# Reordering a period of an attention layer: matmuls grouped by format, one key split, row sums once a pair

### What does this kernel compute?

```python
q = _rope(q, cos_h, sin_h)                       # 16 heads of 64
k = _rope(k, cos_h, sin_h)                       # 4 heads of 64
k = jnp.repeat(k, rep, axis=1)                   # rep = 4
v = jnp.repeat(v, rep, axis=1)
attn = jax.nn.softmax(jnp.einsum('bhqd,bhkd->bhqk', q, k) * ATTN_SCALE, axis=-1)
out = jnp.einsum('bhqk,bhkd->bhqd', attn, v)
...
x = x + _layernorm(_L0_attn_ref(_layernorm(x), ...))
x = x + _layernorm(_L0_ffn_ref(_layernorm(x), ...))
```

### What does the change do?

Four things change in the attention stage. The order of TensorE's work in a period: a projection always stands between `scores_t` and `scores`, a turn always at the end behind `attend`, and the projection of the output before `attend`. The jobs: a projection in each period but every fourth, its turn a period later (two where that fourth lies between; the last one in the next batch), the transpose of x at the end of the batch before. The keys: Pool writes the rotated keys of every head twice, side by side, four transposes turn a key tile, and one ScalarE copy and one VectorE subtraction split it, in place of four each. The row sums: Pool adds all four key tiles of a pair, and TensorE sums the rows once for a pair. VectorE's queue follows the new order.

```diff
-    PREP = {(0, 1): ("x", 0), (0, 2): ("proj", 0), (1, 1): ("proj", 1), (1, 2): ("turn", 0),
-            ...
-            (14, 1): ("turn", 11)}
+    PROJ_AT = [r for r in range(PERIODS - 1) if r % 4 != 3]
+    TURN_AT = [r + 1 for r in PROJ_AT[:-1]] + [PERIODS]
...
+    prep_jobs = {(4 * g - 1, 1): ("max", g, 0) for g in range(ALL // 4)}
+    for c in range(1, NB):
+        first = (c - 1) * PERIODS
+        prep_jobs[first - 1, 2] = ("x", c, 0)
+        for n in range(PROJ):
+            prep_jobs[first + PROJ_AT[n], 1] = ("proj", c, n)
+            prep_jobs[first + TURN_AT[n], 2] = ("turn", c, n)
...
# Pool
         def rotate(c, n):
...
+            products = rope_c[n % 2][:].rearrange("p (a h e i) -> p a h e i", a=2, e=2, i=HALF)
+            twice = rope_s[n % 2][:].rearrange("p (h d e i) -> p h d e i", d=2, e=2, i=HALF)
+            part = [[products[:, a, :, e, :].unsqueeze(2).to_broadcast([P, NKV, 2, HALF]) for e in range(2)] for a in range(2)]
+            nc.gpsimd.tensor_tensor(twice[:, :, :, 0, :], part[0][0], part[1][1], ALU.subtract)
+            nc.gpsimd.tensor_tensor(twice[:, :, :, 1, :], part[0][1], part[1][0], ALU.add).then_inc(rope_sum, 1)

         def add_probs(t):
...
+            total = probs_sum[:, t // 2 % 2, :, :]
+            if t % 2 == 0:
+                nc.gpsimd.tensor_tensor(total, probs[:, at, :, :], probs[:, at + 1, :, :], ALU.add).then_inc(add_done, 1)
+            else:
+                pool.wait_ge(exp_done, 2 * t + 1)
+                pool.wait_ge(add_done, t)
+                nc.gpsimd.tensor_tensor(total, total, probs[:, at, :, :], ALU.add).then_inc(half_added, 1)
+                pool.wait_ge(exp_done, 2 * t + 2)
+                pool.wait_ge(half_added, t // 2 + 1)
+                nc.gpsimd.tensor_tensor(total, total, probs[:, at + 1, :, :], ALU.add).then_inc(add_done, 1)
# ScalarE, key tiles (VectorE's subtraction alike)
-            for s in range(2):
-                src = bank[s * HD:s * HD + HD, 0:2 * P].rearrange("p (h t) -> p h t", h=2)
-                for d in range(2):
-                    last = nc.scalar.activation(k_pair[c % 2][d * HD:d * HD + HD, s:NKV:2, 0, cols], src, ACT.Copy)
-            last.then_inc(stacked_hi, 1)
+            nc.scalar.activation(k_pair[c % 2][:, :, 0, cols], bank.rearrange("p (h t) -> p h t", h=NKV), ACT.Copy).then_inc(stacked_hi, 1)
# VectorE, a period
+                if kind == "turn":
+                    stack_lo(c, n)
...
                 if b > 0 and spread_at(r, 1) is not None:
                     scale_out(b - 1, spread_at(r, 1))
+                if kind == "proj":
+                    rope_products(c, n)
                 if t + AHEAD < ALL:
                     maxima(2 * (t + AHEAD))
                     maxima(2 * (t + AHEAD) + 1)
+                if b > 0 and spread_at(r, 2) is not None:
+                    scale_out(b - 1, spread_at(r, 2))
# TensorE
-                for h in range(4 if col < 2 else 2):
-                    last = turn(bank[:, h * P:(h + 1) * P], rope_c[n % 2][:, h * P:(h + 1) * P], ident[:])
+                src = (rope_c if col < 2 else rope_s)[n % 2]
+                for h in range(4):
+                    last = turn(bank[:, h * P:(h + 1) * P], src[:, h * P:(h + 1) * P], ident[:])
...
                 scores_t(2 * t)
                 scores_t(2 * t + 1)
-                beside(b, r, 1)
+                if b > 0 and spread_at(r, 1) is not None:
+                    spread_inverse(b - 1, spread_at(r, 1))
+                ...
+                prepare(t, 1)
                 if t + AHEAD < ALL:
                     scores(2 * (t + AHEAD))
                     scores(2 * (t + AHEAD) + 1)
+                if b > 0 and spread_at(r, 2) is not None:
+                    spread_inverse(b - 1, spread_at(r, 2))
+                if b > 0 and O_PROJ <= r < O_PROJ + PAIRS:
+                    project(b - 1, r - O_PROJ)
                 if t > 0:
                     attend(t - 1)
-                    row_sums(t - 1)
-                beside(b, r, 2)
+                if t % 2 == 0 and t > 0:
+                    row_sums(t // 2 - 1)
+                prepare(t, 2)
+                if b > 0 and r == Y_COPY:
+                    turn_y(b - 1)
```

More of the change, by code:

```diff
@@ L241, in layer_program @@
     add_done = sem("add_done")
+    half_added = sem("half_added")
     sums_done = sem("sums_done")
@@ L321, in tile_and_columns @@
         return (n, 2) if n < TT else ((n - TT) % TT, (n - TT) // TT)
-    PREP = {(0, 1): ("x", 0), (0, 2): ("proj", 0), (1, 1): ("proj", 1), (1, 2): ("turn", 0),
[L326 to L330, removed]
-            (14, 1): ("turn", 11)}
+    PROJ_AT = [r for r in range(PERIODS - 1) if r % 4 != 3]
+    TURN_AT = [r + 1 for r in PROJ_AT[:-1]] + [PERIODS]
     TURN_MAX = (3, 7, 11, 15)
+    assert len(PROJ_AT) == PROJ
     first_jobs = [("x", 0), ("proj", 0)]
@@ L337, in layer_program, with job_at @@
         first_jobs.append(("turn", n))
-    later_jobs = [PREP[at] for at in sorted(PREP)]
-    assert sorted(later_jobs) == sorted(first_jobs)
-    PREP_PE = len(later_jobs)
+    prep_jobs = {(4 * g - 1, 1): ("max", g, 0) for g in range(ALL // 4)}
[5 more added lines that the diff above has]
+            prep_jobs[first + TURN_AT[n], 2] = ("turn", c, n)
+    prep_order = sorted(prep_jobs)
+    assert len(prep_order) == ALL // 4 + (NB - 1) * (1 + 2 * PROJ)
+    counted = [(0,) + job for job in first_jobs] + [(c, kind, n) for kind, c, n in (prep_jobs[at] for at in prep_order) if kind != "max"]
+    position = {job: k for k, job in enumerate(counted)}
     def prepared(c, job):
-        return c * PREP_PE + (later_jobs if c else first_jobs).index(job) + 1
-    def prep_at(b, r, side):
-        return PREP.get((r, side)) if 0 <= r and b + 1 < NB else None
+        return position[(c,) + job] + 1
+    def job_at(t, side):
+        return prep_jobs.get((t, side), (None, 0, 0))
     def prep_bank(c, job):
@@ L355, in prep_bank @@
         return ps_prep[:]
-    X_STATS, X_NORM = 14, 15
+    X_STATS, X_NORM = 13, 14
     INV_HI = 1
@@ L362, in layer_program @@
     O_PROJ = 6
-    Y_COPY, Y_STAT, Y_NORMED = 14, 14, 15
+    Y_COPY, Y_NORMED = 14, 15
     def spread_at(r, side):
@@ L522, in rotate @@
         def rotate(c, n):
-            heads = 8 if tile_and_columns(n)[1] < 2 else NKV
-            c4 = rope_c[n % 2][:, 0:heads * HD].rearrange("p (h e i) -> p h e i", e=2, i=HALF)
-            s4 = rope_s[n % 2][:, 0:heads * HD].rearrange("p (h e i) -> p h e i", e=2, i=HALF)
             pool.wait_ge(roped, c * PROJ + n + 1)
-            nc.gpsimd.tensor_tensor(c4[:, :, 0, :], c4[:, :, 0, :], s4[:, :, 1, :], ALU.subtract)
-            nc.gpsimd.tensor_tensor(c4[:, :, 1, :], c4[:, :, 1, :], s4[:, :, 0, :], ALU.add).then_inc(rope_sum, 1)
+            if tile_and_columns(n)[1] < 2:
+                c4 = rope_c[n % 2][:].rearrange("p (h e i) -> p h e i", e=2, i=HALF)
+                s4 = rope_s[n % 2][:].rearrange("p (h e i) -> p h e i", e=2, i=HALF)
+                nc.gpsimd.tensor_tensor(c4[:, :, 0, :], c4[:, :, 0, :], s4[:, :, 1, :], ALU.subtract)
+                nc.gpsimd.tensor_tensor(c4[:, :, 1, :], c4[:, :, 1, :], s4[:, :, 0, :], ALU.add).then_inc(rope_sum, 1)
+                return
@@ L530, in add_probs @@
         def add_probs(t):
[L531 to L533 removed]
+            if t % 2 == 0:
+                pool.wait_ge(exp_done, 2 * t + 2)
+                if t >= 4:
+                    pool.wait_ge(sums_done, t // 2 - 1)
             at = 2 * t % 4
[L535 removed]
+            total = probs_sum[:, t // 2 % 2, :, :]
@@ L554, in slot @@
                 t = b * PERIODS + r
-                job = prep_at(b, r - 1, 2)
-                if job and job[0] == "proj":
-                    rotate(b + 1, job[1])
                 if b > 0 and O_PROJ <= r < O_PROJ + PAIRS:
@@ L566, in slot @@
                 add_probs(t)
-                job = prep_at(b, r, 1)
-                if job and job[0] == "proj":
-                    rotate(b + 1, job[1])
+                kind, c, n = job_at(t, 1)
+                if kind == "proj":
+                    rotate(c, n)
         def experts_slot(b, left=0, first=False):
@@ L698, in slot @@
                 t = b * PERIODS + r
-                job = prep_at(b, r - 1, 2)
-                if job and job[0] == "turn":
-                    stack_hi(b + 1, job[1])
+                kind, c, n = job_at(t - 1, 2)
+                if kind == "turn":
+                    stack_hi(c, n)
+                if kind == "x" and t > 0:
+                    x_hi(c)
                 if b > 0 and r == Y_COPY:
@@ L705, in slot @@
                 exp(2 * t + 1)
[L706 to L712, removed]
+                kind, g, n = job_at(t, 1)
+                if kind == "max":
+                    copy_max(g)
                 if last and r == A_BIAS:
@@ L774, in _ @@
         copy_max(0)
+        x_hi(1)
         for b in range(NB):
@@ L835, in rope_products @@
```

(90 more changed lines are left out.)

4 lines of the change are left out of this document (3 added, 1 removed).

### What did one profiled run look like?

How to read it: one execution, slowest core, us unless ns; L and a number is a source line. 1 busy time by engine, 2 the same in 40 slices (tenths; PEclk the granted TensorE clock), 3 DMA queues, 4 the chain that set the end, 5 groups by cost and what they waited for, 6 DMA issues and landing times.

```text
span 2657.4 us, 39516 instructions
## 1 busy us (share of the span) xinstructions
PE 2438.4 (92%) x14078; PEld 1412.8 (53%) x14078; DVE 1747.4 (66%) x3043; ACT 1323.1 (50%) x1995; POOL 1494.3 (56%) x1222
## 2 busy tenths in 40 slices
PE   7799999999999999999999999999988888888887
PEld 5344444545444444545444454544456766666676
DVE  4656666675766666575766667575666677776765
ACT  2344444444444444444444444444446667666666
POOL 1354655546564554646465554655456666666666
PEclk8899999999999999999999999999999999999999
DMA  1000000000000000000000000000200000000000
GB/s 54 5 1 9 13 1 13 1 13 1 13 5 9 13 1 13 1 13 1 13 13 1 13 1 13 1 9 12 57 17 13 22 15 24 16 20 16 20 20 21
DMA packets 59398, 33.98 MB, mean 13 GB/s; under 512 B 4022, under 2 KB 58340, under 8 KB 58988
## 3 DMA queue, kind: packets, MB, share of 16 engines
q1 hardware_dynamic: 57452, 30.55, 4.0%
q10 hardware_dynamic: 1792, 1.36, 0.2%
HBM read 23.51 MB, written 8.39 MB: 12 GB/s over the span
## 4 chain that ended last, share of the span: by engine, by line
PE 62%; ACT 14%; issue 11%; DVE 8%; POOL 3%; DVEq 1%; POOLq 0%; DMA 0%; ACTq 0%; SPq 0%
PE ps_out L1259 17%; ACT probs L630 10%; PE ps_pair L1218 5%; PE ps_sum L1271 5%; PE ps_pair L1241 4%; DVE k_pair L853 4%; PE ps_prep L1194 3%; ACT k_pair L621 3%; PE ps_pair L1247 3%; PE ps_pair L1243 3%; PE ps_pair L1245 3%; PE ps_prep L1200 2%; POOL gated_lo L549 2%; PE ps_prep L1195 2%; PE ps_prep L1196 2%
## 5 line engine op out<-in xcount | busy, mean ns | idle before, releaser
L535 POOL TENSOR_TENSOR probs_sum<-probs 128x1024 f32<-128x1024 f32 x256 | 606.1, 2368 | 571.4 <-ACT probs L630 571.2
L863 DVE TENSOR_REDUCE neg_max<-ps_pair 128x2 f32<-128x1024 f32 x512 | 609.8, 1219 | 262.8 <-PE ps_pair L1218 262.2
L630 ACT ACTIVATE probs<-ps_pair 128x1024 f32<-128x1024 f32 x512 | 499.6, 1025 | 463.7 <-PE ps_pair L1247 462.6
L549 POOL TENSOR_TENSOR gated_lo<-gated,gated_hi 128x512 fp32r<-128x512 f32 x320 | 419.9, 1322 | 209.6 <-ACT gated_hi L683 201.0
L1259 PE MATMUL ps_out<-probs,v_sb 128*64 128x512 f32 x2048 | 495.9, 605 | 0.0
L527 POOL TENSOR_TENSOR rope_c<-rope_c,rope_s 128x256 f32<-128x256 f32 (+1 forms) x192 | 123.3, 642 | 314.0 <-DVE rope_s L836 314.0
L1218 PE MATMUL ps_pair<-k_pair,q_block 64*128 64x512 f32 x1024 | 230.7, 486 | 23.6 <-DVE neg_max L863 5.2
L831 DVE TENSOR_TENSOR rope_c<-ps_prep,cos_sb 128x256 f32<-128x256 f32 (+1 forms) x180 | 107.6, 598 | 199.7 <-PE ps_prep L1196 199.3
L1259 PEld LDWEIGHTS ps_out<-probs,v_sb 128*64 128x64 f32 x2048 | 124.0, 136 | 215.4 <-issue 215.4
L674 ACT ACTIVATE hidden<-ps_pair,bias_cols 128x512 f32<-128x512 f32 x256 | 176.0, 688 | 108.3 <-PE ps_pair L1341 101.2
L1241 PE MATMUL ps_pair<-q_block,k_pair 64*128 64x512 f32 x1024 | 229.2, 443 | 0.7 <-issue 0.7
(11 more groups left out here) (189 smaller groups left out, 4370.8 us busy)
## 6 DMA issues: line engine op xcount, KB each, us to landing
x_in<-in_L_attn_x_dram SPq DMA_DIRECT2D x16, 256.0 KB, 3.3
x_again<-in_L_attn_x_dram SPq DMA_DIRECT2D x16, 256.0 KB, 3.5
x_after_attention<-y_t SPq DMA_DIRECT2D x16, 256.0 KB, 2.5
x_in<-x_after_attention SPq DMA_DIRECT2D x16, 256.0 KB, 3.0
xe_again<-x_after_attention SPq DMA_DIRECT2D x16, 256.0 KB, 3.1
out_dram<-out_sb SPq DMA_DIRECT2D x16, 256.0 KB, 2.3
sel_raw<-const_sel_dram SPq DMA_DIRECT2D x1, 1024.0 KB, 7.6
spread_raw<-const_spread_dram SPq DMA_DIRECT2D x1, 1024.0 KB, 7.4
```

The source lines that it names most:

```text
L535: nc.gpsimd.tensor_tensor(probs_sum[:, t % 2, :, :], probs[:, at, :, :], probs[:, at + 1, :, :], ALU.add).then_inc(add_done, 1)
L549: nc.gpsimd.tensor_tensor(gated_lo[:, c % RING, :], gated[:, c % RING, :], gated_hi[:, c % RING, :].bitcast(F32), ALU.subtract).then_inc(g ...
L630: nc.scalar.activation(probs[:, s % 4, :, :], ps_pair[s % 2][:], ACT.Exp).then_inc(exp_done, 1)
L863: nc.vector.reduce_max(neg_max[:, group % 2, qt, pair % GP:P:HD], ps_pair[i][:], AX_X, negate=True).then_inc(max_done, 1)
```

### How fast was the old version?

| | |
|---|---|
| median of the runs | 2663.44 us |
| profiled execution, its own time | 2659.23 us |
| its span | 2657.4 us |
| PE busy | 2438.4 us (92%) |
| DVE busy | 1747.4 us (66%) |
| ACT busy | 1323.1 us (50%) |
| POOL busy | 1494.3 us (56%) |
| mean granted TensorE clock | 0.982 |

### What was expected?

TensorE was taken to set the pace through the attention stage; 73 + 45 + 26 + 29 - 15, about 158 us of gain, led to a forecast of 2500 us, range 2430 to 2580.

### What happened to the run time?

The edit saved 1.5% of the run time.

The changed kernel takes 2624.15 us (median of 4 runs, 2621.16 to 2625.46) against 2662.68 us before: the ratio is 0.9853 (95% interval 0.9836 to 0.9870), a gain of 38.5 us where 158 were forecast, outside the range of 2430 to 2580.

What follows compares the result with a forecast made beforehand.

Steps and rivals of the forecast that it cites:

- the new order of jobs and matmuls: TensorE's attention stream: fewer format switches, 29 us, and half the wait for the exponentials, 26 us over 16 batches.
- grouping by format: Some six groups of transposes a batch between rounded-format TensorE matmuls: grouping them was to give 29 us.
- shorter waits for the exponentials: TensorE's weight loads wait 6.6 us in two batches; half was to go over 16 batches, 26 us.
- the additional work of Pool: Half a period's 1.2 us more on Pool, loaded to 56% of the span; little counted beyond the other terms.
- row sums: TensorE's slots of 0.57 us a period; half of the 256 periods lose them, 73 us.
- keys: TensorE's wait for partial subtractions: three quarters gone over 15 batches, 45 us, against 15 us for more transposes.
- its queue can delay the low half of the output: In periods that split the output, Pool could delay the low half for the projection; estimate kept at the sum's low end.
- A switch of format: Between turned columns and scores on TensorE: 0.3 us estimated for leaving and coming back, the basis of the 29 us.

### Why was the prediction wrong?

**Two steps failed, and together they leave 38.5 us of the 158 forecast.** The larger: the new order of jobs and matmuls was counted at 55 us of gain (29 for grouping by format, 26 for shorter waits for the exponentials) and cost 24 us, 79 us short. The other: the additional work of Pool was counted at nearly nothing and cost 47 us. The two terms beside them, row sums and keys, were counted at 103 us together and brought 110.

**Pool's 47 us** come by way of VectorE, whose operations between SBUF tensors stand still while Pool adds; the change makes Pool add three times a pair in place of twice. The residual addition of two SBUF tensors took 2.50 us for 0.69, until Pool's addition was over; TensorE's weight loads waited 2.19 us for the low part of x behind it, and the clock was then granted at 1.2 GHz for a while, for another 1.5 us. Reading one operand from PSUM, with Pool adding as before, brought the operation back to 0.69 us and the kernel from 2624.15 to 2577.21 us: 47 us. The Trainium skill, SBUF — State Buffer, section "Who interferes with whom", states that a VectorE instruction with two SBUF inputs and a Pool instruction that reads SBUF exclude each other, the later one waiting for the end of the other. By that rule the trace agrees: the addition that began 0.43 us into Pool's ended 0.54 us after it.

The steps of the forecast:

- *The row sums give 73 us, half of TensorE's slots for them.* The slots were sized rightly (9.43 to 4.92 us a batch, 72 us over 16 batches). But this part alone made the kernel slower, 2685.46 us: four normalisations of x took 6.08 us beside three additions of Pool in a row. With x normalised a period earlier it took 2619.39 us, and a batch 114.4 in place of 118.1 us: some 44 us, not 73, with the residual addition still at 1.59 us for 0.69. The change does move that norm, which spared it this stall, and met the other one.
- *Little beyond that for Pool; its queue can delay the low half of the output.* This is the second step that failed. I looked for Pool's price in Pool's own queue, but in two batches of the kernel after no matmul of TensorE waits for Pool; I left out what an addition does to VectorE.
- *Three quarters of the key wait, 45 us, less 15 us for transposes: 30 us.* Too small: the keys alone gave 60 us, 2602.83 us, and the wait for their parts went altogether. The term had counted the wait ahead of the projections alone; in the kernel before the turned maxima waited for the same subtractions too, another 2.2 us of TensorE's matmuls in two batches beside 5.4.
- *Grouping by format gives 29 us, the shorter wait for exponentials 26 us.* This is the first step that failed: the new order gave nothing. The weight loads' wait for the exponentials did shrink, from 6.6 to 4.3 us in two batches where 3.3 were expected, but the grouping had no price to save (next point), and the waits that the order brings were put at nothing. The order alone cost 46 us (2709.03 us), 3.2 us a batch: 2.1 of them are longer waits of TensorE's matmuls (11.8 us in two batches for 7.6), and 1.1 stand in no wait; with sums and keys, and with the residual from PSUM, the old order took 2552.96 us and the new one 2577.21, 24 us more. Of these, 19 us are one stall: the first projection now comes before the last output product of the batch before, the copy of v waits for that product (3.10 us), and the maxima, the reciprocal and the low part of q behind it are late. With the rope products, and the copy of v among them, behind the maxima the kernel took 2558.11 us.
- *A switch of format costs TensorE time, 0.3 us for leaving and coming back.* It was the wrong property of the rows. In the kernel after, the last pair of transposed scores (tiles of 64 rows) holds TensorE equally long whether a transpose in the other format follows, or a product in the same format, both with tiles of 128 rows:

```profile
880.32 0.40 PE L1253 MATMUL ps_pair<-max_rows,sel_max 64*128 64x512 f32 x2
...
880.64 0.66 PE L1230 MATMUL ps_prep<-ident,neg_max 128*128 128x128 f32 x4
...
904.67 0.40 PE L1253 MATMUL ps_pair<-max_rows,sel_max 64*128 64x512 f32 x2
...
905.00 0.51 PE L1292 MATMUL ps_post<-inv_split,sel 128*128 128x256 f32 x2
```

  0.32 and 0.33 us, where the next pair of the same kind follows after 0.23 us (from 300 to 1800 us the medians are 0.324, 0.323 and 0.228 us, at 39, 52 and 207 places). The price, some 0.1 us, goes with the change of tile shape. The Trainium skill, TensorEngine Tiling (Array Packing), section "Key Properties", says that a change of tiling mode drains the engine; the rows agree that such a change costs time, and a change of format adds nothing in them. Putting the output projection and the second spread behind the turn, of the same shape, gave 23 us (2557.54 to 2534.48 us) without one format switch less, and TensorE waited no less; so ordered, the new order is 18 us below the old one (2552.96 us). The new order had put them between matmuls of 64 rows or columns, and each turn ahead of transposed scores. The trace of the kernel before had shown it: there a turn ahead of such a product took 0.03 us from its last transpose to the product's first matmul, though the format changes, and 0.20 us ahead of transposed scores (medians; some seven and four places a batch). The new order gave up these seven, and about as many projections that stood ahead of products of their own shape (0.23 us for 0.33). Seven times 0.17 and seven times 0.10 us are 1.9 us a batch, an estimate, which covers the 1.1 that stand in no wait.

By the measured times: sums and keys without their stalls are worth 110 us (2663 to 2553), the new order costs 24 (to 2577), the residual addition beside Pool 47 (to 2624). These are differences along one row of kernels, so that they add up to the 38.5 us is no further check; another order of steps could share them out otherwise.

### What carries over to other kernels?

Before work is given to an idle Pool, look at what VectorE does between SBUF tensors at that time: a light operation can grow to the length of Pool's, and if something waits for it, the gain is lost elsewhere. Where an operand can stay in PSUM, or the operation can move to a stretch without Pool, it need not: the residual addition took its 0.69 us in both ways here. Before a job is moved, look at what waits for it on the way round a batch: the copy of v that came to wait for an output product cost 19 us. And read a switch of the matmul stream off two neighbours that differ in one property only, before ordering by it.

### What did the hardware show?

- VectorE's addition of two SBUF tensors of 128x512 took 0.69 us alone and 2.50 us beside Pool's addition; with one operand in PSUM 0.69 us beside Pool.
- Four VectorE normalisations from SBUF to SBUF took 6.08 us beside three Pool additions in a row; a period earlier, beside no addition of Pool, 1.09 us.
- Leaving matmuls of 64 rows for matmuls of 128 costs some 0.1 us in the same format and in another; four transposes ahead of matmuls of their own shape took 0.42 us, ahead of matmuls of 64 rows 0.59.
